# First attention of a four-stage kernel: four buffers for the halves instead of three, weights landing in the swap buffer, cosine and sine tables doubled on chip, and new orders of work

### What is the reference?

```python
def _L0_attn_ref(x, wq, wk, wv, wo):
    q = jnp.einsum('bsd,dnh->bsnh', x, wq)
    k = jnp.einsum('bsd,dnh->bsnh', x, wk)
    v = jnp.einsum('bsd,dnh->bsnh', x, wv)
    q = llama_rope(q)            
    k = llama_rope(k)
    q = q / jnp.sqrt(jnp.asarray(head_dim, q.dtype))
    logits = jnp.einsum('bqnh,bknh->bnqk', q, k)
    logits = jnp.where(causal[None, None, :, :], logits, jnp.asarray(-1e+30, logits.dtype))
    probs = jax.nn.softmax(logits.astype(jnp.float32), axis=-1).astype(v.dtype)
    attn = jnp.einsum('bnqk,bknh->bqnh', probs, v)
    return jnp.einsum('bqnh,nhd->bqd', attn, wo)
...
x = L0_attn_x
x = _layernorm(x + _L0_attn_ref(x, L0_attn_wq, L0_attn_wk, L0_attn_wv, L0_attn_wo), axis=-1)
x = _layernorm(x + _L0_ffn_ref(x, L0_ffn_weight, L0_ffn_scale), axis=-1)
x = _layernorm(x + _L1_attn_ref(x, L1_attn_Wq, L1_attn_Wk, L1_attn_Wv, L1_attn_Wo), axis=-1)
x = _layernorm(x + _L1_ffn_ref(x, L1_ffn_gate_w, ...), axis=-1)
```

### What does the change do?

`halves` gets a fourth buffer, and the waits and semaphores of the turning DMA count by four. `w_raw` is no tile of its own any more but a view of `swapped`, so the load of the next head's weights also waits until the rotations of its head are done. The cosines and sines come in with one contiguous load each (two instead of eight) into the second half's room of `cosT` and `sinT`; VectorE and ScalarE write each twice, side by side, with four copies each. VectorE takes the two copies of `sinT`'s last 512 columns over from ScalarE. All five order strings are new: steps stand in other places, other PSUM banks are used, and `mix0.0` belongs to the running head where it was done ahead.

```diff
--- before.py
+++ after.py
@@ -241,46 +241,46 @@
...
 TENSOR_ORDER = """
-    out0:1 mix1.0 scores9.1:4 values2:5 out1:6 mix2.0 mix2.1 scores10.0:0 scores10.1:4 scores11.0:2 out2:5 mix3.0
-    scores11.1:6 values3:5 mix3.1 scores12.0:0 scores12.1:2 scores13.0:5 project0.1:4+ mix4.0 out3:1 scores13.1:2
-    mix4.1 mix4.2 scores14.0:0 scores14.1:5 project0.0:4+ scores15.0:2 mix5.0 out4:4 scores15.1:0 project1.1:5+
-    mix5.1 mix5.2 project1.0:4+ project2.1:6+ out5:3 project2.0:5+ mix6.0 project3.1:2+ mix6.1 mix6.2 mix6.3
-    scores0.0:4+ scores1.0:3+ scores2.0:6+ scores3.0:1+ out6:0 mix7.0 project3.0:4+ values0:3+ mix7.1 scores4.0:0+
-    mix7.2 scores5.0:5+ mix7.3 scores6.0:0+ scores7.0:2+ scores8.0:5+ mix0.0+ out7:1 scores8.1:0+ values1:4+
+    mix0.0 scores9.1:6 scores10.0:0 scores10.1:4 values2:5 mix1.0 out0:6 scores11.0:2 scores11.1:5 values3:6 out1:4
+    mix2.0 mix2.1 scores12.0:0 scores12.1:2 out2:4 scores13.0:5 mix3.0 mix3.1 project0.1:4+ mix4.0 scores13.1:0
+    out3:4 scores14.0:2 mix4.1 mix4.2 project0.0:4+ scores14.1:0 scores15.0:5 project1.1:4+ mix5.0 scores15.1:2
+    out4:1 mix5.1 mix5.2 project1.0:1+ project2.1:5+ scores0.0:4+ scores1.0:3+ project2.0:6+ out5:1 scores2.0:2+
+    mix6.0 mix6.1 scores3.0:4+ mix6.2 mix6.3 project3.1:3+ scores4.0:0+ scores5.0:4+ out6:2 mix7.0 project3.0:6+
+    scores6.0:0+ values0:2+ mix7.1 mix7.2 scores7.0:2+ mix7.3 scores8.0:0+ scores8.1:4+ values1:5+ out7:6
     scores9.0:2+"""
...
 POOL_ORDER = """
-    halve_low7.0 halve_low8.0 halve_low8.1 lower3.0 halve_low9.0 halve_low9.1 halve_low10.0 halve_low10.1 split+
-    halve_low11.0 halve_low11.1 halve_low12.0 rotate0.1+ halve_low12.1 halve_low13.0 halve_low13.1 rotate0.0+
-    lower0.1+ halve_low14.1 halve_low14.0 halve_low15.0 rotate1.1+ lower0.0+ lower1.1+ halve_low15.1 rotate1.0+
-    rotate2.1+ halve_low0.0+ lower1.0+ halve_low1.0+ lower2.1+ halve_low2.0+ halve_low3.0+ rotate2.0+ lower2.0+
-    rotate3.1+ halve_low4.0+ halve_low5.0+ lower3.1+ split_out+ halve_low6.0+ rotate3.0+"""
+    halve_low8.0 halve_low8.1 split_out halve_low9.0 halve_low9.1 halve_low10.0 lower3.0 halve_low10.1 halve_low11.0
+    split+ halve_low11.1 halve_low12.0 halve_low12.1 halve_low13.0 rotate0.1+ halve_low13.1 rotate0.0+ halve_low14.0
+    lower0.1+ lower0.0+ halve_low14.1 halve_low15.0 rotate1.1+ halve_low15.1 rotate1.0+ lower1.1+ lower1.0+
+    halve_low0.0+ halve_low1.0+ halve_low2.0+ halve_low3.0+ rotate2.1+ rotate2.0+ lower2.1+ halve_low4.0+ lower2.0+
+    halve_low5.0+ rotate3.1+ rotate3.0+ halve_low6.0+ halve_low7.0+ lower3.1+"""
 QUEUE_ORDER = """
-    turn7.0 turn8.0 turn8.1 turn9.0 turn9.1 turn10.0 load+ turn10.1 turn11.0 swap0.1+ turn11.1 turn12.0 swap0.0+
-    turn13.0 turn12.1 turn13.1 swap1.1+ turn14.0 turn15.0 swap1.0+ turn14.1 swap2.1+ turn15.1 turn0.0+ turn1.0+
-    swap2.0+ turn2.0+ turn3.0+ swap3.1+ turn4.0+ turn5.0+ swap3.0+ load_out+ turn6.0+"""
+    turn7.0 turn8.0 load_out turn9.0 turn8.1 turn9.1 turn10.0 turn11.0 turn10.1 turn11.1 swap0.1+ turn12.0 swap0.0+
+    turn13.0 turn12.1 turn13.1 swap1.1+ turn14.0 swap1.0+ turn15.0 turn14.1 turn15.1 turn0.0+ swap2.1+ swap2.0+
+    turn1.0+ turn2.0+ turn3.0+ swap3.1+ turn4.0+ swap3.0+ turn5.0+ load+ turn6.0+"""
 
 
 def steps_of(order):
@@ -299,6 +299,7 @@
 SHARES = [(j, p) for j in range(PAIRS) for p in range((2 * j + 1) // 8 + 1)]
 PART_X = (1, 0)
 LIFT = 15.0 * math.log(2.0)
+HALVES = 4
 
 
 def banks_of(order):
@@ -376,7 +377,6 @@
             return core.ctx.enter_context(nc.semaphore("l0_" + n))
 
         zero = sb("zero", [P, 1])
-        w_raw = sb("w_raw", [P, KT, QKV])
         w_hi, w_lo = sb("w_hi", [P, KT, QKV], F32R), sb("w_lo", [P, KT, QKV], F32R)
         wo_raw = sb("wo_raw", [P, D])
         wo_hi, wo_lo = sb("wo_hi", [P, D], F32R), sb("wo_lo", [P, D], F32R)
@@ -387,19 +387,21 @@
         qk_hi, qk_lo = sb("qk_hi", [P, 2, T], F32R), sb("qk_lo", [P, 2, T], F32R)
         v_hi, v_lo = sb("v_hi", [P, TILES, HD], F32R), sb("v_lo", [P, TILES, HD], F32R)
         probs = sb("probs", [P, 3, 8 * P])
-        halves = sb("halves", [P, 3, 8, 2, P], F16)
+        halves = sb("halves", [P, HALVES, 8, 2, P], F16)
         turned = sb("turned", [P, 3, 8, 2, 2, P], F16)
         pT_hi, pT_lo = (sb(n, [P, 2, 4, 2 * P], F32R) for n in ("pT_hi", "pT_lo"))
         a_hi, a_lo = sb("a_hi", [P, 2, 2 * P], F32R), sb("a_lo", [P, 2, 2 * P], F32R)
         part_max, row_max, neg_max = sb("part_max", [P, TILES, 2]), sb("row_max", [P, TILES]), sb("neg_max", [P, TILES])
         part_sum, row_sum, row_inv = sb("part_sum", [P, TILES, 2]), sb("row_sum", [P, TILES]), sb("row_inv", [P, TILES])
+        w_raw = swapped[:, :, :].rearrange("p b c -> p (b c)")[:, 0:KT * QKV].rearrange("p (k c) -> p k c", k=KT)
         mask32 = probs[:, 2, 0:P]
+        cos_raw, sin_raw = cosT[:, 0:T // 2], sinT[:, 0:T // 2]
         cos_natural = [probs[:, m, :].rearrange("p (t a c) -> p t a c", a=2, c=HALF) for m in range(2)]
         sin_natural = [x[:, :, :].rearrange("p b (t a c) -> p (b t) a c", a=2, c=HALF) for x in (direct, crossed)]
 
         consts_in, consts_cast, tables_turned, tables_done, w_in, wo_in, w_split, wo_split, upper_split = (sem(n) for n in (
             "consts_in", "consts_cast", "tables_turned", "tables_done", "w_in", "wo_in", "w_split", "wo_split", "upper_split"))
-        zeroed = sem("zeroed")
+        zeroed, cos_doubled, sin_doubled = sem("zeroed"), sem("cos_doubled"), sem("sin_doubled")
         projected, multiplied, rotated, upper_done, lower_done, values_out, v_hi_done, v_lo_done = (sem(n) for n in (
             "projected", "multiplied", "rotated", "upper_done", "lower_done", "values_out", "v_hi_done", "v_lo_done"))
         scored, part_max_done, row_max_done, neg_max_done, exped, halved_high, halved_low = (sem(n) for n in (
@@ -407,7 +409,7 @@
         pT_hi_done, pT_lo_done, mixed, a_hi_done, a_lo_done, sum_done, inv_done, pair_out, out_free = (sem(n) for n in (
             "pT_hi_done", "pT_lo_done", "mixed", "a_hi_done", "a_lo_done", "sum_done", "inv_done", "pair_out", "out_free"))
         swapped_in = [sem(f"swapped_in{n}") for n in range(2)]
-        turned_in = [sem(f"turned_in{n}") for n in range(3)]
+        turned_in = [sem(f"turned_in{n}") for n in range(HALVES)]
 
         PARTS = [(c, x) for c in range(T // BANK) for x in PART_X]
 
@@ -429,15 +431,13 @@
         def turn_due(head, back, n):
 
             h, ahead = head
-            return at(h, 128, (ahead - back) * 128 + 16 * (n // 3 + 1))
+            per = 16 * (len(PIECES) // HALVES)
+            return at(h, per, (ahead - back) * per + 16 * (n // HALVES + 1))
 
         def loads(sp):
-            sp.dma_start(w_raw[:, :, :], wqkv[0, :, :, :]).then_inc(w_in, 16)
-            for n, tables in (("cos", cos_natural), ("sin", sin_natural)):
-                source = consts[:, CONST[n][0]:CONST[n][1]].rearrange("p (m t c) -> p m t c", m=2, c=HALF)
-                for m, natural in enumerate(tables):
-                    for a in range(2):
-                        sp.dma_start(natural[:, :, a, :], source[:, m, :, :]).then_inc(consts_in, 16)
+            sp.dma_start(w_raw, wqkv[0, :, :, :]).then_inc(w_in, 16)
+            for n, to in (("cos", cos_raw), ("sin", sin_raw)):
+                sp.dma_start(to, consts[:, CONST[n][0]:CONST[n][1]]).then_inc(consts_in, 16)
             sp.dma_start(mask32, consts[:, CONST["causal"][0]:CONST["causal"][1]]).then_inc(consts_in, 16)
             sp.dma_start(wo_raw[:, :], wo[0, :, :]).then_inc(wo_in, 16)
 
@@ -467,7 +467,7 @@
                     sp.wait_ge(pT_hi_done, due(head, back, "widen_high", j, g))
                     sp.wait_ge(pT_lo_done, due(head, back, "widen_low", j, g))
                 sp.dma_start_transpose(turned[:, place_of, 0:m, :, i % 2, :].rearrange("p n a c -> p (n a) c"),
-                                       halves[:, n % 3, 0:m, :, :].rearrange("p n a c -> p (n a c)")).then_inc(turned_in[n % 3], 16)
+                                       halves[:, n % HALVES, 0:m, :, :].rearrange("p n a c -> p (n a c)")).then_inc(turned_in[n % HALVES], 16)
 
             for h in range(-1, H0):
                 for name, which, ahead in QUEUE:
@@ -481,7 +481,8 @@
                         after = h + ahead + 1
                         if name == "load":
                             sp.wait_ge(w_split, after)
-                            sp.dma_start(w_raw[:, :, :], wqkv[after, :, :, :]).then_inc(w_in, 16)
+                            sp.wait_ge(rotated, all_of((h, ahead), 0, "rotate"))
+                            sp.dma_start(w_raw, wqkv[after, :, :, :]).then_inc(w_in, 16)
                         else:
                             sp.wait_ge(wo_split, after)
                             sp.dma_start(wo_raw[:, :], wo[after, :, :]).then_inc(wo_in, 16)
@@ -493,10 +494,10 @@
                 if exists(head, 1):
                     pool.wait_ge(projected, all_of(head, 1, "project"))
                     pool.wait_ge(values_out, all_of(head, 1, "values"))
```

(74 more changed lines are left out.)

### What does the profiler show before the change?

How to read it: one execution, slowest core, us unless ns; L and a number is a source line. 1 busy time by engine, 2 the same in 40 slices (tenths; PEclk the granted TensorE clock), 3 DMA queues, 4 the chain that set the end, 5 groups by cost and what they waited for, 6 DMA issues and landing times. The chain is left out here.

```text
span 2123.6 us, 37807 instructions
## 1 busy us (share of the span) xinstructions
PE 1906.6 (90%) x12784; PEld 1689.8 (80%) x12784; DVE 1530.3 (72%) x3424; ACT 1359.6 (64%) x2756; POOL 1153.3 (54%) x843
## 2 busy tenths in 40 slices
PE   5999999999999999999999999984899999997971
PEld 4888888888888888888888888873799999985750
DVE  2787888777887787778787878777566666667825
ACT  2777777776777777767777777773455565553220
POOL 2776777766777767667777776741122222220061
PEclk7999999999999999999999999996799999999996
DMA  4677787776877767777777777661101110005065
GB/s 114 123 137 139 135 148 127 142 133 118 146 138 140 140 126 138 129 131 137 133 135 139 131 138 135 126 113 35 45 20 46 30 44 19 21 11 184 1 176 145
DMA packets 633411, 231.88 MB, mean 109 GB/s; under 512 B 585276, under 2 KB 605500, under 8 KB 633236
## 3 DMA queue, kind: packets, MB, share of 16 engines
q1 hardware_dynamic: 630163, 225.46, 54.6%
q0 software_dynamic: 3072, 4.20, 1.1%
HBM read 34.80 MB, written 10.49 MB: 21 GB/s over the span
## 5 line engine op out<-in xcount | busy, mean ns | idle before, releaser
L525 POOL TENSOR_TENSOR l_halves<-l_probs,l_halves 128x1024 f16<-128x1024 f32 (+7 forms) x384 | 602.4, 1579 | 227.6 <-ACT l_halves L701 225.3
L793 DVE TENSOR_REDUCE l_pT_lo<-l_turned 128x1024 fp32r<-128x1024 f16 (+1 forms) x320 | 352.1, 1109 | 136.7 <-DMA l_turned<-l_halves 86.6
L701 ACT ACTIVATE l_halves<-l_probs 128x1024 f16<-128x1024 f32 (+7 forms) x384 | 309.1, 806 | 157.7 <-DMA l_turned<-l_halves 156.3
L624 PE MATMUL PV<-l_pT_hi,l_v_hi 128*128 128x256 f32 (+1 forms) x1152 | 328.5, 285 | 15.2 <-ACT l_pT_hi L713 12.7
L713 ACT ACTIVATE l_pT_hi<-l_turned 128x1024 fp32r<-128x1024 f16 (+1 forms) x320 | 303.6, 970 | 46.2 <-issue 21.8
L625 PE MATMUL PV<-l_pT_lo,l_v_hi 128*128 128x256 f32 (+1 forms) x1152 | 327.0, 284 | 0.0
L626 PE MATMUL PV<-l_pT_hi,l_v_lo 128*128 128x256 f32 (+1 forms) x1152 | 326.4, 283 | 0.0
L692 ACT ACTIVATE l_probs<-S,l_neg_max 128x1024 f32<-128x1024 f32 (+6 forms) x240 | 222.0, 925 | 56.9 <-POOL l_halves L525 21.2
L514 POOL TENSOR_TENSOR l_direct<-l_direct,l_swapped 128x512 f32<-128x512 f32 x128 | 165.3, 1292 | 162.0 <-DMA l_swapped<-l_crossed 161.9
L771 DVE TENSOR_REDUCE l_part_max<-S 128x1 f32<-128x1024 f32 (+6 forms) x240 | 236.3, 984 | 20.4 <-PE S L608 18.9
L624 PEld LDWEIGHTS PV<-l_pT_hi,l_v_hi 128*128 128x128 f32 x1152 | 222.0, 193 | 26.1 <-ACT l_pT_hi L713 18.5
(11 more groups left out here) (278 smaller groups left out, 5633.6 us busy)
## 6 DMA issues: line engine op xcount, KB each, us to landing
l_swapped<-l_crossed SPq DMA_DIRECT2D x256, 128.0 KB, 2.5
l_w_raw<-in_wqkv SPq DMA_DIRECT2D x16, 384.0 KB, 3.2
l_turned<-l_halves SPq DMA_TRANSPOSE x384, 4.3
moe_wgu<-in_w_gu SPq DMA_DIRECT2D x16, 352.0 KB
routed<-moe_zeros SPq DMA_DIRECT2D x4, 1024.0 KB, 8.5
moe_y_routed<-routed SPq DMA_DIRECT2D x8, 512.0 KB, 7.4
l_late_hi<-l_v_hi SPq DMA_DIRECT2D x28, 128.0 KB, 2.3
l_late_lo<-l_v_lo SPq DMA_DIRECT2D x28, 128.0 KB, 2.4
```

The lines of the kernel that those rows point to most:

```text
L525: pool.tensor_tensor(halves[:, n % 3, 0:m, 1, :], probs[:, n % 3, 0:m * P].rearrange("p (n c) -> p n c", c=P), halves[:, n % 3, 0:m, 0, :] ...
L624: pe.matmul(PV[:, cols], v_hi[:, k, :], hi, start=(k == 0), stop=False)
L701: act.activation(halves[:, n % 3, 0:m, 0, :], probs[:, n % 3, 0:m * P].rearrange("p (n c) -> p n c", c=P), ACT.Copy).then_inc(halved_high, 1)
L793: dve.tensor_reduce(pT_lo[:, CHUNKS.index((j, g)) % 2, 0:m, :], turned[:, SHARES.index((j, g // 2)) % 3, start:start + m, 1, :, :].rearran ...
```

### How fast was the old version?

| what | value |
|---|---|
| median of 3 runs | 2126.31 us (2123.62 to 2128.82) |
| the profiled execution: its time | 2125.89 us |
| its span | 2123.6 us |
| TensorE matmul busy over the span | 1906.6 us (90%) |
| VectorE, ScalarE, GpSimd busy | 1530.3, 1359.6, 1153.3 us (72%, 64%, 54%) |
| mean granted clock of TensorE | 0.957 |

### What was predicted before the run?

The prediction took TensorE as setting the pace, its idle time of about 70 us bounding what new orders win. It summed 2126.3 - 11 (idle time) - 3 (start) to about 2112 us, 8 times in 10 between 2088 and 2131.

### Did it help?

New time over old: 0.959, so faster.

| | before | changed |
|---|---|---|
| median, us | 2124.97 (2121.86 to 2128.82, 4 runs) | 2038.49 (2031.87 to 2043.17, 4 runs) |
| span of the profiled execution, us | 2123.6 | 2029.8 |
| TensorE matmul busy, us | 1906.6 | 1867.4 |
| mean granted clock | 0.957 | 0.965 |

The ratio is 0.959 with a 95% interval of 0.9558 to 0.9622: the changed kernel is 86 us faster.

The account below looks back on a forecast made before the run.

Parts of the forecast that it names:

- TensorE sets the pace, and its idle time is what can be won: Running heads of the first attention: a new order wins at most TensorE's idle 41.7 us in 800, about 70 us.
- A sixth of that idle time goes, 11 us: Running heads: with the fourth buffer and new orders, a sixth of TensorE's 70 us idle time goes, 11 us.
- ScalarE's wait for the turning DMA: ScalarE's high half, 200 to 1400 us: 139.0 us of waiting, claimed to be beside the path most of the time.
- The rival, new orders that fit worse, 2139 us: Each of 16 heads: half a microsecond more TensorE idle at two places, 16 us, giving about 2139 us; slower: chance 0.17.
- The start gives 3 us: Start of the kernel: sooner loads and shared last copies, less the cost of doubling copies, give a net 3 us.
- The loads: Start: two contiguous table loads instead of eight should land about 4 us sooner.
- the doubling copies: Start: four copies that double the tables on the chip put some 2.4 us back.
- the last copies: End of the start: handing two copies of 512 columns to VectorE takes 1.2 us off.
- The filling of the first head stays as it is: First head, TensorE busy only 22.39 of 30 us: its filling is left about as it is.

### Why the prediction failed on its size

**The main cause.** Nearly all of the 86 us (2124.97 to 2038.49, ratio 0.959) comes from the five new orders of work and the fourth buffer for the halves together, and from neither alone; some 3 us are the new start. With three buffers the new orders took 2247.3 us, 5.5% slower than before. With the old orders, the new start and the shared weight tile, four buffers took 2143.1 us, 0.7% more than three (2128.4 us). With both, TensorE's idle time in fifteen heads fell from 63.2 to 9.5 us, and a head from 85.7 to 80.0 us. The buffer lets ScalarE run a piece further ahead of the turning DMA, and the new orders live on that lead: without it ScalarE waited 245.6 us in 1000 for that DMA and TensorE 48.6 us for widened halves, with it ScalarE waited 35.4 us and that wait of TensorE was gone.

**"TensorE sets the pace, and its idle time is what can be won": right in kind, too small as a bound.** The forecast took the 41.7 us of idle time in 800, about 70 us in all, as the most that new orders could win. The sixteen heads gave 92 us, though the amount of matmul work stayed the same, as forecast (8119 and 8121 matmuls in fifteen heads). Of the 86.1 us in the first fifteen, 53.7 us are the idle time seen. Another 12.1 us are clock: summed over stretches of 1 us, the granted clock fell short of full speed by 13.8 us before and 1.7 us after. The remaining 20.3 us are found by subtraction; part of each stall that the busy time hides would explain them. One stall of the kernel before shows how it hides:

```profile
761.90 0.27 PE L625 MATMUL PV<-l_pT_lo,l_v_hi 128*128 128x128 f32 x1
762.02 0.28 PE L626 MATMUL PV<-l_pT_hi,l_v_lo 128*128 128x128 f32 x1
763.48 0.38 PE L604 MATMUL TP<-l_qk_hi 128*128 128x256 f32 x1 [1.19 <-DVE l_v_lo L766]
```

Back to back, the matmuls ahead of the stall start 0.12 us apart and are shown busy for 0.28 us. So a stall that the profile shows as 1.19 us is a hole of about 1.34 us in the starts, and one under 0.16 us isn't seen at all. The Trainium skill says in "Trainium Kernel Development and Optimization", section Best Practices, that the distance to the roofline is judged by the share of peak arithmetic (MFU) and the busy share of the weight loads, and not by the busy share of the matmuls. This case's rows agree on the weight loads: from 400 to 1200 us they rose from 84% to 90% of the time (674.8 to 719.2 us), where the matmuls stood at 95% already, and the head got shorter by 7%. And about 1.5 us after that stall the clock fell. In these stretches of 1 us stand the busy times of TensorE, its weight loads, VectorE, ScalarE and GpSimd, then the granted clock, the DMA share and GB/s:

```profile
762.00:763.00 1.00, 0.29 (x4) 0.15 (x2) 1.00 (x2) 1.00 (x3) 1.00 (x2) 1.00 1.29 178
763.00:764.00 1.00, 0.52 (x5) 0.48 (x5) 1.00 (x3) 1.00 (x5) 1.00 (x1) 1.00 0.38 82
...
765.00:766.00 1.00, 1.00 (x7) 1.00 (x6) 1.00 (x4) 1.00 (x3) 0.88 (x1) 0.50 0.15 31
```

0.50 is the level of 1.2 GHz. There were five such falls between 100 and 1400 us before, each within 3 us behind a stall of 1.19 to 1.79 us, worth 13.6 us together. In the changed kernel there was none from 100 to 1280 us. But a stall doesn't always bring a fall: before there were 35 stalls over 0.8 us in that time, and one of 1.68 us at 897 us was followed by none.

**"A sixth of that idle time goes, 11 us": the step that failed.** It was mis-sized by a factor of eight: 92 us. The sixth was reasoned from single waits. ScalarE's wait for the turning DMA, 139.0 us from 200 to 1400 us, was set aside as off the path, since TensorE's largest single wait was only 18.4 us. With the old orders it was off the path: four buffers cut it from 116.9 to 46.5 us between 200 and 1200 us and gained nothing. With the new orders it was on the path: the buffer that takes it away made the difference between 93.8 us a head (three buffers) and 80.0 us (four). What was missed is that five streams in strict order are retimed as one: then all of TensorE's waits can go at once, the small ones for banks, widened halves and low halves too, and from 400 to 1200 us its idle time went from 41.7 to 5.3 us.

**The rival, new orders that fit worse, 2139 us.** It didn't happen, but other orders can lose far more than the half microsecond at two places of a head that it was given. With the DMA queue's old string among the new ones the kernel took 2305.2 us, and with GpSimd's old one too 2539.2 us, though GpSimd is busy only 57% of the span of the changed kernel.

**"The start gives 3 us": right in the sum, by luck in its terms.** In the changed kernel the first projection came 2.9 us sooner (30.1 to 27.2 us). The loads, read by the first instruction that needs them, were done 6.6 us sooner (14.04 instead of 20.67 us) where 4 us had been reckoned, and the doubling copies took 4.6 us on VectorE where 2.4 us had been reckoned; the two errors nearly cancel. So the turning began 2.0 us sooner, and the last copies, shared by two engines, gave the other 0.9 us where 1.2 us had been reckoned. By itself, in the kernel before, the new start brought the first projection 0.9 us sooner and the kernel to 2120.4 us, 6 us faster (2 to 10); most of that went with a higher granted clock in heads that were the same.

**"The filling of the first head stays as it is": right.** From the first projection to the first value product it took 28.5 us before (30.1 to 58.6 us) and 28.3 us after (27.2 to 55.5 us). The second group of value products did come 9.8 us sooner (74.8 to 65.0 us), but only because the new orders place it 9.5 us behind the first group of its head and not 16.2 us.

**What stays open.** Which places in the strings, or which of the new PSUM banks, make the gain: the kernel was not run with other mixtures of old and new strings or with the banks alone. The fourth buffer was not run beside a weight tile of its own. The shared buffer with its later load costs about 8 us with the old orders (2128.4 against 2120.4 us); what it costs with the new ones was not measured.

### What carries over to other kernels?

In a kernel of in-order streams a buffer and the order of work are one change: try them together, and don't judge either by a run of it alone, since here neither gained anything alone and both together made the kernel 4% faster. Don't take TensorE's idle time as the bound on what a better order can win; add the clock falls behind its stalls and the part of each stall that pipelined matmuls cover, and look at the busy share of the weight loads. When one stream's order is changed, look first for a load or a wait that now stands ahead of its producer's new place: a single one held the DMA queue for 12.7 us a head here, in a kernel whose head took 98.1 us instead of 80.0.

### What did the runs show of the hardware?

VectorE's copies from SBUF to SBUF stretched while GpSimd worked on SBUF. Four copies of 128x512 floats, duration ns min/median/max, in the changed kernel:

```profile
L849 DVE COPY l_probs<-l_cosT x4: 413/1210/2018, 14.0 to 18.2; 128x512 f32<-128x512 f32 x4
```

and what GpSimd did meanwhile:

```profile
14.59 1.51 POOL L497 TENSOR_TENSOR l_w_hi<-l_swapped,l_zero 128x768 fp32r<-128x768 f32 x1
16.17 1.86 POOL L500 TENSOR_TENSOR l_w_lo<-l_swapped,l_w_hi 128x768 fp32r<-128x768 f32 x1
```

The single copies, in order:

```profile
14.04 0.74 DVE L849 COPY l_probs<-l_cosT 128x512 f32<-128x512 f32 x1 [0.90 <-DMA l_probs<-in_consts]
14.70 1.68 DVE L849 COPY l_probs<-l_cosT 128x512 f32<-128x512 f32 x1
14.70 3.62 DVE L849 COPY l_probs<-l_cosT 128x512 f32<-128x512 f32 x2
18.24 0.41 DVE L849 COPY l_probs<-l_cosT 128x512 f32<-128x512 f32 x1
```

The third line holds the second and the third copy together; the third took 2.02 us. The second and the third copy each began 0.1 us behind one of GpSimd's operations and each ended 0.3 us behind its end (16.38 after 16.10 us, 18.32 after 18.03 us). The fourth ran with GpSimd idle and took 0.41 us. ScalarE's four copies of the same size at the same time took 0.61 to 0.63 us each. The Trainium skill says in "SBUF — State Buffer", section Terms, that VectorE and GpSimd contend for a shared pair of SBUF ports, which one of them holds for a whole instruction while the other waits, and that ScalarE has ports of its own. The rows agree; no run took GpSimd's work away from there to prove it.

The granted clock was lower the more TensorE stood idle. From 200 to 1200 us it was 1.00 in the changed kernel (idle 6.9 us of 1000), 0.99 before (49.7 us), 0.96 with the new orders on three buffers (94.2 us), and 0.88 with the old strings of GpSimd and the DMA queue (191.3 us).
